# Order of two groups of DMA issues on SyncE's queue in the narrow attentions: loads of Q and K ahead of the store of the reciprocals

### What does this kernel compute?

```python
# layer 0 (l0a): head size 8, ALiBi bias, biases on all projections
q, k, v = (split_heads(x @ W.T + b) for W, b in ((Wq, bq), (Wk, bk), (Wv, bv)))
scores = einsum('bhqd,bhkd->bhqk', q, k) * 8 ** -0.5 + alibi_causal
out = einsum('bhqk,bhkd->bhqd', softmax(scores), v)
y = merge_heads(out) @ Wo.T + bo
# layer 2 (l2a): head size 16 (8 real and 8 imaginary), no bias
scores = (einsum(q_r, k_r) + einsum(q_i, k_i)) / sqrt(8)    # causal mask
out = concat(einsum(probs, v_r), einsum(probs, v_i))
y = merge_heads(out) @ Wo
x = layernorm(x + y)
```

### Which lines change?

In the slot s == 1, SyncE calls `load_qk(i + 1)` first and `store_inv(i - 3)` second; before it was the other way round. Nothing else changes: the waits inside the functions, the buffers and the other engines' programs are the same.

```diff
@@ -2043,10 +2043,10 @@
                 i, s = n // 4, n % 4
                 if s == 0 and live_batch(i + 1):
                     store_qk(i + 1)
+                if s == 1 and live_batch(i + 1):
+                    load_qk(i + 1)
                 if s == 1 and live_batch(i - 3):
                     store_inv(i - 3)
-                if s == 1 and live_batch(i + 1):
-                    load_qk(i + 1)
                 if s == 3 and live_batch(i - 3):
                     load_inv(i - 3)
                 if s == 3 and live_batch(i - 2):
```

### What did one profiled run look like?

One profiled execution on the slowest core, in us unless ns is written; L12 is line 12 of the kernel. 1 busy time (PEld: TensorE's weight loads), 2 busy tenths in 40 slices (PEclk: granted clock), 3 DMA queues, 4 the chain that ended last, 5 costly groups with the idle time before them and its releaser, 6 DMA issues. The chain is left out here.

```text
span 4540.2 us, 84342 instructions
## 1 busy us (share of the span) xinstructions
PE 4084.7 (90%) x30046; PEld 3082.2 (68%) x30046; DVE 2459.8 (54%) x4069; ACT 2453.4 (54%) x5381; POOL 1245.3 (27%) x1311
## 2 busy tenths in 40 slices
PE   4999976999999999876899985999979999999977
PEld 3666643777777777543677773788848888888844
DVE  4666554444444444434465554545435776767655
ACT  2555544666666666644354544554544555555544
POOL 2222300343334333201233330000004455554400
PEclk9999987999999999988899997999988999999989
DMA  3444300000000000000677771000000000000000
GB/s 111 124 120 126 100 5 28 1 2 1 1 2 1 2 1 1 1 10 21 167 185 172 177 181 43 1 1 1 1 21 1 2 2 1 2 2 1 1 6 37
DMA packets 200326, 188.81 MB, mean 42 GB/s; under 512 B 37529, under 2 KB 196840, under 8 KB 199162
## 3 DMA queue, kind: packets, MB, share of 16 engines
q1 hardware_dynamic: 196864, 182.53, 15.6%
q10 hardware_dynamic: 3072, 1.05, 0.1%
HBM read 104.71 MB, written 63.96 MB: 37 GB/s over the span
## 5 line engine op out<-in xcount | busy, mean ns | idle before, releaser
L352 ACT ACTIVATE l1a_probs<-l1a_scores,l1a_top 128x128 f32<-128x128 f32 (+1 forms) x1024 | 423.9, 428 | 6.0 <-DVE l1a_top L395 6.0
L1804 ACT ACTIVATE l2a_pt<-l2a_s_t 128x512 f32<-128x512 f32 x384 | 229.1, 602 | 279.0 <-PE l2a_s_t L1677 278.8
L445 POOL TENSOR_TENSOR l1a_probs<-l1a_probs,l1a_inv 128x256 f32<-128x256 f32 x256 | 157.3, 614 | 690.3 <-DVE l1a_inv L401 690.3
L1804 ACT ACTIVATE l0a_pt<-l0a_s_t 128x512 f32<-128x512 f32 x384 | 229.8, 601 | 210.1 <-PE l0a_s_t L1677 208.7
L344 ACT ACTIVATE l1a_qk<-l1a_b_p 128x512 f32<-128x512 f32 x256 | 153.0, 598 | 304.6 <-PE l1a_b_p L265 304.6
L1451 POOL TENSOR_TENSOR l3a_raw<-l3a_raw,l3a_rms 128x1024 f32<-128x1024 f32 x64 | 184.8, 2906 | 391.0 <-DVE l3a_rms L1334 391.0
L1961 POOL TENSOR_SCALAR_AFFINE_SELECT l2a_pt<-l2a_pt 128x512 f32<-128x512 f32 x256 | 163.3, 638 | 377.6 <-ACT l2a_pt L1804 377.6
L447 POOL TENSOR_TENSOR l1a_probs<-l1a_probs,l1a_inv 128x512 f32<-128x512 f32 x256 | 266.6, 1041 | 0.0
L1446 POOL TENSOR_TENSOR l3a_sq<-l3a_raw 128x1024 f32<-128x1024 f32 x128 | 239.7, 1892 | 6.3 <-ACT l3a_raw L1259 6.3
L298 PE MATMUL l1a_scores<-l1a_qk 64*128 64x128 f32 (+1 forms) x2048 | 237.8, 351 | 0.0
L313 PE MATMUL l1a_b_o<-l1a_probs_t,l1a_vb 128*64 128x256 f32 (+1 forms) x2048 | 222.9, 338 | 2.6 <-DVE l1a_ot L411 2.6
(11 more groups left out here) (332 smaller groups left out, 10836.5 us busy)
## 6 DMA issues: line engine op xcount, KB each, us to landing
l2a_dqk<-l2a_qk SPq DMA_DIRECT2D x64, 512.0 KB, 4.0
l2a_qz<-l2a_dqk SPq DMA_DIRECT2D x192, 128.0 KB, 3.6
l2a_kz<-l2a_dqk SPq DMA_DIRECT2D x96, 256.0 KB, 4.4
l0a_qz<-l0a_dq SPq DMA_DIRECT2D x128, 96.0 KB
l0a_kz<-l0a_dk SPq DMA_DIRECT2D x32, 384.0 KB
l0a_dq<-l0a_qk SPq DMA_DIRECT2D x32, 256.0 KB, 2.4
l0a_dk<-l0a_qk SPq DMA_DIRECT2D x32, 256.0 KB, 2.7
l2a_o_c<-l2a_o_raw SPq DMA_DIRECT2D x128, 64.0 KB, 2.5
```

What stands on the lines that cost most here:

```text
L352: last = nc.scalar.activation(probs[n % KEPT][:, hh, cols], scores[n % 2][:, hh * BANK + cols.start:hh * BANK + cols.stop], ACT.Exp, bias= ...
L445: nc.gpsimd.tensor_tensor(kept[:, :, 0:HALF], kept[:, :, 0:HALF], scale[:, 0, :].unsqueeze(2).to_broadcast([P, 2, HALF]), ALU.mult)
L1804: nc.scalar.activation(pt[m % PT][:, u, :, :], s_t[n % 2][:, :].rearrange("p (h t) -> p h t", h=4), ACT.Exp, scale=a.scale).then_inc(exp_r ...
```

### How fast was the old version?

| | before |
|---|---|
| time, median of 3 runs | 4530.69 us (4524.01 to 4533.95) |
| profiled execution, its own time | 4541.93 us |
| its span | 4540.2 us, granted clock 0.952 |
| PE busy (TensorE) | 4084.7 us, 90% |
| DVE busy (VectorE) | 2459.8 us, 54% |
| ACT busy (ScalarE) | 2453.4 us, 54% |
| POOL busy (GpSimd) | 1245.3 us, 27% |
| DMA share and rate, 44 to 560 us (l0a) | 0.43, 117 GB/s |
| DMA share and rate, 2160 to 2745 us (l2a) | 0.73, 172 GB/s |

### What did the forecast say?

SyncE's round was taken to bound l2a: 2.4 to 3.9 us added, less 0.5, in each of 28 batches, likeliest 74 us in all, and nothing in l0a. That gave 4604 us, range 4560 to 4635.

### Did it help?

Slower: a run takes 3.2% more time than it did.

| | before | after |
|---|---|---|
| time, median of 4 runs each | 4527.35 us (4523.05 to 4533.95) | 4675.34 us (4663.60 to 4681.64) |
| span of the profiled execution | 4540.2 us | 4679.9 us |
| granted clock | 0.952 | 0.935 |

The kernel became slower: the recorded ratio is 1.0315, with a 95% interval of 1.0287 to 1.0344 (the quotient of the two medians is 1.0327). By the medians that is 148 us, where 74 were forecast; the two profiled executions differ by 139.7 us.

A forecast was written before the change was run, and what follows sets the result against it.

The forecast's parts named there:

- The mechanism: In l2a: SyncE's round of 17.5 us sets the pace, and the reciprocals' store must be issued and its landing awaited openly.
- The added wait: In l2a: issue 0.33 us plus landing, 2.3 us by itself or 3.8 us behind K loads; 2.4 to 3.9 us a round.
- The gain to be set against it: In l2a: Q and K loads no longer wait for late reciprocals; 1.7 us in a third of batches, 0.5 us a batch.
- The slack in l0a: In l0a: SyncE waits 3.8 us a batch for the reciprocals, so earlier loads and a later store change nothing.
- The path to the other side: In l2a: TensorE sets the pace, hiding the landing; earlier loads cut about 15 us of K waits, to 4515 us; faster 7%.

### Why the direction was right and the size was wrong

**The main cause.** SyncE issues its DMAs of an attention in one fixed order. The change put the store of the softmax reciprocals behind the loads of Q and K, and the next function in the order, the load of these reciprocals, must wait for the landing of that store. Before, the landing passed while the loads of Q and K were issued. After, SyncE does nothing during it: 105.3 us of waits in l2a and 101.5 us in l0a, 3.2 to 3.3 us a batch. With the order of before, and only a 16 KB store with a wait for its landing added behind the loads, the kernel took 4678.4 us against 4536.9 us before on the same chip. That is a ratio of 1.0301 (1.0262 to 1.0341), where the change has 1.0315 (1.0287 to 1.0344). With the changed order, and the store of the reciprocals issued on ScalarE's queue, it took 4524.5 us. So the open wait is the cause, and the earlier loads are not.

**The mechanism was forecast, for l2a.** The prediction said that SyncE's round (its DMAs for one batch, from one store of Q and K to the next) sets l2a's pace. It also said that the reciprocals' store no longer passes while SyncE waits for the landing of Q and K, and that its own landing comes into the open. The trace shows this: the round has no pause except the waits, and its mean grew from 18.04 to 21.86 us.

**The added wait was sized too small.** The prediction had 2.4 to 3.9 us a round for it. Its own terms, an issue of 0.33 us and a landing of 2.3 to 3.8 us, add up to 2.6 to 4.1 us. Measured from the store's issue to the first load of the reciprocals it is 4.36 us. The gain to be set against it was forecast as 0.5 us and is about 0.3 us (the loads of Q and K start 5.44 us behind their store before, 5.10 after). By these two the round should grow by 4.0 us; it grew by 3.82 us, where 1.9 to 3.4 were forecast. Times 27 rounds that is 103 us, and the trace has 100 us for l2a where 74 were forecast. The error was to take the middle between the landing of before and one behind the loads. The lower end, 2.3 us, was called the landing by itself, but before, the store mostly stood right behind the store of Q and K, which was still in flight. After the change it stands in every full round right behind three K loads of 256 KB each, and it landed in a median of 4.1 us, so only the upper end applied.

The Trainium skill, page "DMA: Bandwidth & Descriptors", section "Queues, rings and completion order", says that on each DMA engine the descriptors of a queue are consumed in ring order. The trace agrees as far as it goes: the same 16 KB landed in 1.4 us in l0a when issued ahead of the loads and in 3.8 us when issued behind them. No run here separates that order from plain sharing of the DMA engines.

**The slack in l0a was miscounted, and this is the step that failed.** The prediction said that l0a would not change, because SyncE waits 3.8 us a batch there for the reciprocals. That wait isn't all slack, that is, time that can be added elsewhere without lengthening the round. Part of it passes while SyncE would have had to wait anyway, for the landing of Q and K: with the reciprocals out of the way the loads of Q and K start 4.27 us behind the store of Q and K, on average, in place of 6.54 us. The real slack was the difference, 2.3 us a round. What was added, from the reciprocals' store to their first load, is 3.93 us. The difference of 1.7 us has to lengthen the round, and it grew by 1.5 us, from 15.49 to 17.02 us. That made the 38 us in l0a. With the change in l2a alone the kernel took 4628.2 us, with l0a's round at 15.21 us. The prediction took the whole of this wait as slack in l0a, but in l2a, where it looked at the landing of Q and K as well, only 0.5 us a round. The two queues are alike: SyncE waited for the reciprocals in l2a too, 83.2 us in 30 batches (2.8 us each), of which about 0.3 us a round was slack. The 100 us of l2a alone, on top of the 4530.7 us that the prediction started from, end at 4631 us, under the forecast's upper end of 4635; l0a's 38 us lie beyond it.

**The path to the other side did not come about.** It said that TensorE rather than SyncE paces l2a, so that the landing would hide. TensorE's weight loads waited 99.0 us for the K tiles of l2a after, against 44.2 us before, so SyncE's round decides. The other half of that path said that earlier loads are worth something. It may have a grain of truth: with the landing out of SyncE's round the kernel is 0.3% faster than before (ratio 0.9971, 0.9954 to 0.9988). That run also took one issue off SyncE's queue, and the two are not told apart.

**Another explanation that was tested.** The reciprocals come later, and VectorE waits for them (31.5 us in l2a after). With the loads of the outputs put ahead of the loads of the reciprocals, in the changed order, VectorE waited 63.1 us, and the kernel took 4564.7 us, 111 us less than with the change. That move fills the landing with 3.2 us of issues that were due in any case, and it starts them earlier. So VectorE's wait for the reciprocals is not what cost the time, and a SyncE that idles less gave most of it back.

### What carries over to other kernels?

A queue that issues everything in one fixed order is a serial path of its own. Add up one round of it with its waits, and when a store and the load that reads it back come to stand side by side, the landing is in that sum. Put other issues between the two, or issue the store on another queue. A wait seen in such a queue is slack only by what is left of it once the next wait in the order is taken off: two waits that overlap must not be counted twice. For a small transfer right behind large ones on the same queue, look for its landing in that place: here it was 3.8 to 4.1 us, close to the 4.3 us of the K loads ahead of it in l2a, and not the 1.4 to 2.3 us that it took in its old place.

### What was not expected of the hardware?

A store of 16 KB landed in a median of 1.4 us when issued ahead of the loads of l0a, in 3.8 us behind them, and in 2.8 us from ScalarE's queue. There it was issued at about the time of the loads of Q and K, in 27 of the first 28 batches between 1.1 us ahead of the first of them and 2.1 us behind it. The Trainium skill, page "DMA: Bandwidth & Descriptors", section "Issuing engines are not separate DMA queues", says that DMAs of all issuing engines run on the same 16 DMA engines and interleave. The 2.8 us agrees, since another queue did not bring the 1.4 us back.

A wait of TensorE also slowed the work behind it. This is the changed kernel in l0a, TensorE's timeline around one wait for K:

```profile
332.84 0.47 PE L1677 MATMUL l0a_s_t<-l0a_qz,l0a_kz 99*128 99x512 f32 x1
336.68 0.39 PE L1687 MATMUL l0a_s_near<-l0a_mask_q,const_ident_b 128*128 128x512 bf16 x1 [3.37 <-DMA l0a_kz<-l0a_dk]
336.72 0.75 PE L1690 MATMUL l0a_s_near<-l0a_kz,l0a_qz 98*128 98x128 f32 x4
337.31 0.70 PE L1677 MATMUL l0a_s_t<-l0a_qz,l0a_kz 99*128 99x512 f32 x1
337.81 0.65 PE L1699 MATMUL l0a_s_far<-l0a_mask_q,const_ident_b 128*128 128x256 bf16 x2
338.11 1.20 PE L1702 MATMUL l0a_s_far<-l0a_kz,l0a_qz 98*128 98x256 f32 x4
```

Busy time by stretch of the same kernel, with the granted clock, DMA share and GB/s as the last three columns:

```profile
320.00:333.00 13.00, 12.34 (x118) 8.73 (x112) 8.16 (x13) 6.66 (x13) 3.91 (x6) 1.00 0.37 103
336.68:340.00 3.32, 3.32 (x17) 2.36 (x21) 1.34 (x2) 0.82 (x2) 0.00 (x0) 0.60 0.11 27
341.00:349.00 8.00, 8.00 (x75) 5.70 (x73) 4.87 (x8) 3.96 (x7) 2.08 (x4) 1.00 0.46 128
```

Ahead of the wait the granted clock is 1.00 (2.4 GHz). Behind 3.37 us of idle time it is 0.60 over the next 3.3 us, most of it at the lower level (1.2 GHz), and the four far-score matmuls take 1.20 us where they take 0.72 us at the full clock (at 330.10 and at 342.49 us). From 2300 to 2600 us, in l2a, the granted clock went from 0.95 before to 0.87 after. How much this adds to the slowdown was not measured. In these 300 us TensorE was busy for 276.0 us before and for 255.4 us after, so it had more idle time in spite of the lower clock.
